# Per-sample pair sums on 32-row strips of TensorE in a fused recommender kernel

**Trace summary.** The page is one execution under the profiler, slowest core; times in us unless marked ns, Lnnn a source line. Parts: engine busy times, 40 slices in busy tenths (PEclk is TensorE's granted clock), DMA queues, the critical chain, the costliest instruction groups (busy, mean ns, idle before and its releaser), DMA issues.

```text
span 473.2 us, 7913 instructions
## 1 busy us (share of the span) xinstructions
PE 410.1 (87%) x2688; PEld 229.4 (48%) x2688; DVE 295.1 (62%) x465; ACT 285.7 (60%) x934; POOL 312.3 (66%) x324
## 2 busy tenths in 40 slices
PE   0007598779998999999999999999999999999987
PEld 0002233235554565556555465556555655556576
DVE  3416578658567776765666667777776566668430
ACT  0012077576576747776777647774777677764752
POOL 4777777777777777777777777777777777700000
PEclk9999599898999999999999999999999999999999
DMA  8585687778887888878788888888887888887000
GB/s 226 131 210 160 185 268 242 202 219 253 211 247 230 273 208 217 270 221 232 210 245 230 231 224 253 236 249 220 240 241 209 224 246 240 235 248 239 3 1 0
DMA packets 43934, 99.69 MB, mean 211 GB/s; under 512 B 9803, under 2 KB 21973, under 8 KB 43766
## 3 DMA queue, kind: packets, MB, share of 16 engines
q1 hardware_dynamic: 29090, 85.25, 59.9%
q0 software_dynamic: 10240, 5.26, 8.2%
q10 hardware_dynamic: 4564, 8.68, 6.9%
HBM read 90.76 MB, written 8.39 MB: 210 GB/s over the span
## 4 chain that ended last, share of the span: by engine, by line
POOL 62%; issue 20%; PE 9%; DMA 5%; ACT 2%; DVE 1%; SPq 1%; DVEq 0%
POOL gath L161 62%; PE bank_C L362 4%; PE bank_H L362 3%; DMA op<-xs_d 2%; DMA gath<-in_table,ids_sb 2%; PE bank_G L362 1%; DMA xs_d<-gath 1%; DMA base_sb<-in_base 1%; DVE z L210 1%; ACT pq L249 1%; ACT gq L249 1%; PE bank_T L369 0%; ACT xblk L249 0%; SPq L183 0%; DVE gq L229 0%
## 5 line engine op out<-in xcount | busy, mean ns | idle before, releaser
L161 POOL DMA_INDIRECT gath<-in_table,ids_sb x320 | 312.1, 975 | 102.2 <-issue 97.2
L210 DVE TENSOR_TENSOR z<-op 117x512 f32<-117x512 f32 x448 | 280.7, 697 | 143.7 <-DMA op<-xs_d 136.8
L362 PE MATMUL bank_H<-z,w1s 117*64 117x512 f32 x896 | 223.9, 624 | 52.0 <-DVE z L210 51.2
L362 PEld LDWEIGHTS bank_H<-z,w1s 117*64 117x64 f32 x896 | 56.5, 139 | 146.1 <-issue 97.3
L362 PEld LDWEIGHTS bank_G<-xblk,hx 128*103 128x103 f32 x512 | 67.3, 169 | 50.9 <-issue 26.8
L362 PE MATMUL bank_G<-xblk,hx 128*103 128x156 f32 x512 | 83.6, 307 | 0.4 <-DVE gq L229 0.4
L249 ACT ACTIVATE gq<-bank_G 39x156 f32<-39x156 f32 (+5 forms) x279 | 77.8, 279 | 3.2
L249 ACT ACTIVATE hx<-bank_T 128x512 f32<-128x512 f32 x31 | 18.7, 602 | 94.5 <-PE bank_T L369 94.5
L249 ACT ACTIVATE xblk<-bank_X 32x156 f32<-32x156 f32 x256 | 74.3, 290 | 2.2
L249 ACT ACTIVATE pq<-bank_G 64x240 f32<-64x240 f32 (+1 forms) x192 | 64.5, 336 | 4.3 <-PE bank_G L362 0.8
L362 PE MATMUL bank_C<-pq,w2f 128*128 128x128 f32 x320 | 37.7, 278 | 0.2 <-ACT pq L249 0.2
(11 more groups left out here) (22 smaller groups left out, 112.0 us busy)
## 6 DMA issues: line engine op xcount, KB each, us to landing
op<-xs_d SPq DMA_DIRECT2D x160, 468.0 KB
gath<-in_table,ids_sb POOLq DMA_INDIRECT x320
xh<-xs_d ACTq DMA_DIRECT2D x32, 156.0 KB
xs_d<-gath SPq DMA_DIRECT2D x32, 140.0 KB
xs_d<-gath SPq DMA_DIRECT2D x32, 100.0 KB
w2f<-in_w ACTq DMA_DIRECT2D x1, 1280.0 KB, 10.4
wt_sb<-in_wt ACTq DMA_DIRECT2D x1, 512.0 KB, 12.2
xs_d<-gath SPq DMA_DIRECT2D x32, 15.0 KB
```

Source lines behind the costliest of these rows:

```text
L161: pool.indirect_dma_start(out=gath[:, k % NG, j, :], out_offset=None, in_=table, in_offset=bass.IndirectOffsetOnAxis(ap=ids_sb[:, k, j:j + ...
L210: nc.vector.tensor_tensor(z[:, n, cols], op[:, k % NO, a, cols], op[:, k % NO, b, cols], ALU.mult).then_inc(s_z, 1)
L362: return nc.tensor.matmul(dst, lhsT, rhs, start=first, stop=last)
```

**Old kernel.**

| | us |
|---|---|
| median of 3 runs | 474.99 (473.85 to 478.32) |
| profiled execution, its own time | 475.04 |
| span of its profile | 473.2 |
| TensorE matmuls busy | 410.1 (87%) |
| TensorE weight loads busy | 229.4 (48%) |
| VectorE busy | 295.1 (62%) |
| ScalarE busy | 285.7 (60%) |
| GpSimd busy | 312.3 (66%) |

**Reference program.**

```python
def _cin_layer(h0, h, W):                      # W: (F0*Fi, K)
    Wr = W.reshape(F0, Fi, K)
    return jnp.einsum('bid,bjd,ijk->bkd', h0, h, Wr)

e = jnp.stack([tbl_f[ids[:, f]] for f in range(39)], axis=1)   # (1024, 39, 32)
conv1 = _cin_layer(e, e, W1)                   # W1: (39*39, 128)
hidden1, final1 = conv1[:, :64, :], conv1[:, 64:, :]
conv2 = _cin_layer(e, hidden1, W2)             # W2: (39*64, 128)
z = jnp.sum(jnp.concatenate([final1, conv2], axis=1), axis=2)  # (1024, 192)
h = jnp.concatenate([z, dense_ctx], axis=1)    # (1024, 208)
h = jnp.maximum(h @ W_top1 + b_top1, 0.0)      # 512
h = jnp.maximum(h @ W_top2 + b_top2, 0.0)      # 256
y = h @ W_top3                                 # 1
```

**Change tried.** The pair sums of each sample are now one matmul of 39 columns for hidden and one for x, on the 32 partitions (row strip) that hold its dimensions and on the column strips 0 to 63 and 64 to 102: 64 matmuls a step, 128 passes, each with its own stationary part. The samples on each row strip write a bank of their own, four banks in all, filled at once; the copies to `pq` and `gq` each take all 32 samples. `xblk` and its copies go, x is transposed into `bank_T` after the gram of the step before, and the order of samples in the gather is changed to match. The chunk's steps share one bank by column ranges, with other waits: ScalarE waits for all four dense-1 results at once. For the last chunk every result has a bank of its own.

```diff
...
     PL = len(SHIFTS)
     XH = 2 * F
     HXW = HID + F
-    FILLS = [(0, 3), (3, 6), (6, 8)]
-    NF = len(FILLS)
     FRESH = [(0, 1, 2), (), (), (3,), (), (), (4,)]
     TURN = max(first + (BLOCKS - 1) * step for first, step in SHIFTS)
...
         z = sb("z", [ROWS, NP, COLS])
         h_sb = sb("h_sb", [P, HALF])
         hx = sb("hx", [P, 2, TILES, HXW])
-        xblk = sb("xblk", [P, 2, TILES, G4, F])
         pq = sb("pq", [P, ILO, RING * G])
         gq = sb("gq", [GROWS, THIRD, RING * G])
...
         bank_H = [pb("bank_H0"), pb("bank_H1")]
         bank_T = pb("bank_T")
-        bank_X = pb("bank_X")
-        bank_G = [pb("bank_G0"), pb("bank_G1")]
-        bank_C = [pb("bank_C0"), pb("bank_C1")]
+        banks_G = ctx.enter_context(nc.psum_tensor("banks_G", [P, G4, 512], FP32))
+        bank_C = pb("bank_C")
         s_ids = sem("s_ids")
         s_w1 = sem("s_w1")
...
         block = ctx.enter_context(nc.Block())
+        def step_bank(c, n):
+
+            own = {1: bank_H[0], 2: bank_H[1], 3: banks_G[:, 0], 4: banks_G[:, 1], 5: banks_G[:, 2], 6: banks_G[:, 3], 7: bank_T}
+            if c == NCH - 1 and n in own:
+                return own[n][:, 0:CW]
+            if c == NCH - 2 and n == NM - 1:
+                return bank_T[:, 0:CW]
+            at = (0, 0, 0, 1, 2, 3, 0, 1, 0)[n] * CW
+            return bank_C[:, at:at + CW]
+
         def in_chunk(c):
             return c * CW % (RING * G), c * CW
+
+        def of_group(p0, p1, f0, f1):
+
+            return banks_G[p0:p1, :, 0:TILES * F].rearrange("p g (t f) -> p f g t", f=F)[:, f0:f1]
+
+        def in_samples(ring, k):
+
+            return ring[:, :, (k % RING) * G:(k % RING + 1) * G].rearrange("p f (g t) -> p f g t", g=G4)
         def write_rows(engine, k):
...
             def copy_hiddenT(k):
                 act.wait_ge(s_ht, k + 1)
                 if k >= 2:
-                    act.wait_ge(s_pg, NF * (k - 1))
+                    act.wait_ge(s_pg, k - 1)
                 copy(hx[:, k % 2, :, 0:HID].rearrange("p (g t) c -> p t g c", g=2),
                      bank_T[:, :].rearrange("p (t g c) -> p t g c", t=TH, g=2)).then_inc(s_hT, 1)
             def place_x(k):
                 act.wait_ge(s_xt, k + 1)
+                if k >= 2:
+                    act.wait_ge(s_pg, k - 1)
+                copy(hx[:, k % 2, :, HID:HXW].rearrange("p (h t) f -> p h t f", h=2),
+                     bank_T[:, 0:TH * XH].rearrange("p (t f h) -> p h t f", t=TH, h=2)).then_inc(s_xc, 1)
+
+            def copy_pg(k):
+                act.wait_ge(s_pg, k + 1)
                 if k == 0:
                     act.wait_ge(s_clear, 1)
-                if k >= 2:
-                    act.wait_ge(s_pg, NF * (k - 1))
-                src = bank_X[:, 0:TH * XH].rearrange("p (t f h) -> p t f h", t=TH, h=2)
-                for h in range(2):
-                    tiles = slice(h * TH, (h + 1) * TH)
-                    copy(hx[:, k % 2, tiles, HID:HXW], src[:, :, :, h])
-                    for g in range(G4):
-                        part = slice(g * D, (g + 1) * D)
-                        last = copy(xblk[part, k % 2, tiles, g, :], src[part, :, :, h])
-                last.then_inc(s_xc, 1)
-
-            def copy_pg(k):
-                for j, (t0, t1) in enumerate(FILLS):
-                    act.wait_ge(s_pg, NF * k + j + 1)
-                    if k == 0 and j == 0:
-                        act.wait_ge(s_clear, 2)
-                    if j == 0:
-                        if k >= RING:
-                            act.wait_ge(s_fin, NM * ((k - RING) // CHUNK) + 2)
-                    src = bank_G[(NF * k + j) % 2][:, 0:(t1 - t0) * G4 * F].rearrange("p (s f) -> p f s", f=F)
-                    cols = slice((k % RING) * G + t0 * G4, (k % RING) * G + t1 * G4)
-                    copy(pq[0:HID, :, cols], src[0:HID, 0:ILO])
-                    last = copy(pq[HID:P, 0:IHI, cols], src[0:HID, ILO:F])
-                    if k < NK - 1:
-                        for p0, n, i0 in GPACK:
-                            last = copy(gq[p0:p0 + n, :, cols], src[HID:HID + n, i0:i0 + THIRD])
-                    last.then_inc(s_pgc, 1)
+                if k >= RING:
+                    act.wait_ge(s_fin, NM * ((k - RING) // CHUNK) + 2)
+                copy(in_samples(pq[0:HID], k), of_group(0, HID, 0, ILO))
+                last = copy(in_samples(pq[HID:P, 0:IHI], k), of_group(0, HID, ILO, F))
+                if k < NK - 1:
+                    for p0, n, i0 in GPACK:
+                        last = copy(in_samples(gq[p0:p0 + n], k), of_group(HID, HID + n, i0, i0 + THIRD))
+                last.then_inc(s_pgc, 1)
             def finished(c, n):
-                act.wait_ge(s_fin, NM * c + n + 1)
-                return bank_C[(NM * c + n) % 2]
+                done = n + 1 if c == NCH - 1 else (1, 2, 6, 6, 6, 6, 8, 8, 9)[n]
+                act.wait_ge(s_fin, NM * c + done)
+                return step_bank(c, n)
             def end_conv2(c):
                 copy(c2_sb[:, :], finished(c, 0)[0:K2, 0:CW]).then_inc(s_fc, 1)
...
                         end_mlp1(c)
                     if k == MLP2_AT[c]:
                         end_mlp2(c)
+                    if k == MLP3_AT[c] and c >= NCH - 2:
+                        end_mlp3(c)
+
+            def among(k):
+                for c in range(NCH - 2):
                     if k == MLP3_AT[c]:
                         end_mlp3(c)
             load_x(0)
+            place_x(0)
+            load_x(1)
             for k in range(NK + 1):
                 if 0 < k < NK:
                     copy_hidden(k - 1)
                     copy_hiddenT(k - 1)
-                if k < NK:
-                    place_x(k)
                     if k + 1 < NK:
                         load_x(k + 1)
-                else:
+                    among(k)
+                if k == NK:
                     behind(NK)
                 if k > 0:
                     copy_pg(k - 1)
+                if 0 < k < NK:
+                    place_x(k)
                 if k < NK:
                     behind(k)
             behind(NK + 1)
...
             def transpose_hidden(k):
                 pe.wait_ge(s_h, k + 1)
+                pe.wait_ge(s_xc, k + 1)
+                for t in range(TH):
+                    last = nc.tensor.transpose(bank_T[:, t * P:(t + 1) * P], h_sb[:, t * P:(t + 1) * P], ident_f[:, :])
+                last.then_inc(s_ht, 1)
+
+            def transpose_x(k):
+                pe.wait_ge(s_xh[k % NO], 16 * (k // NO + 1))
                 if k > 0:
                     pe.wait_ge(s_hT, k)
                 for t in range(TH):
-                    last = nc.tensor.transpose(bank_T[:, t * P:(t + 1) * P], h_sb[:, t * P:(t + 1) * P], ident_f[:, :])
-                last.then_inc(s_ht, 1)
-
-            def transpose_x(k):
-                pe.wait_ge(s_xh[k % NO], 16 * (k // NO + 1))
+                    last = nc.tensor.transpose(bank_T[:, t * XH:(t + 1) * XH], xh[:, k % NO, t * P:(t + 1) * P], ident_f[0:XH, 0:XH])
+                last.then_inc(s_xt, 1)
+
+            def gram(k):
+                pe.wait_ge(s_hT, k + 1)
+                pe.wait_ge(s_xc, k + 1)
                 if k > 0:
-                    pe.wait_ge(s_xc, k)
-                for t in range(TH):
-                    last = nc.tensor.transpose(bank_X[:, t * XH:(t + 1) * XH], xh[:, k % NO, t * P:(t + 1) * P], ident_f[0:XH, 0:XH])
-                last.then_inc(s_xt, 1)
-
-            def gram(k, j):
-                t0, t1 = FILLS[j]
-                if j == 0:
-                    pe.wait_ge(s_hT, k + 1)
-                    pe.wait_ge(s_xc, k + 1)
-                if NF * k + j >= 2:
-                    pe.wait_ge(s_pgc, NF * k + j - 1)
-                if k == NK - 1 and j >= 2:
-                    pe.wait_ge(s_gqc, j - 1)
-                for n, t in enumerate(range(t0, t1)):
-                    last = matmul(bank_G[(NF * k + j) % 2][0:HXW, n * G4 * F:(n + 1) * G4 * F], hx[:, k % 2, t, :],
-                                  xblk[:, k % 2, t, :, :].rearrange("p g f -> p (g f)"))
+                    pe.wait_ge(s_pgc, k)
+                for t in range(TILES):
+                    for g in range(G4):
+                        part = slice(g * D, (g + 1) * D)
+                        for p0, p1 in [(0, HID), (HID, HXW)]:
+                            last = matmul(banks_G[p0:p1, g, t * F:(t + 1) * F], hx[part, k % 2, t, p0:p1], hx[part, k % 2, t, HID:HXW])
                 last.then_inc(s_pg, 1)
             def main(k, products):
...
             def copied(c, n):
                 if NM * c + n > 0:
                     pe.wait_ge(s_fc, NM * c + n)
-                return bank_C[(NM * c + n + 1) % 2]
             def conv2(c):
                 at, _ = in_chunk(c)
                 if c == 0:
                     pe.wait_ge(s_w2, 16)
-                bank = copied(c, -1)
-                pe.wait_ge(s_pgc, NF * CHUNK * (c + 1))
```

(83 more changed lines are left out.)

**Estimate beforehand.** TensorE was taken to bound the steady part, gathers close behind. Pair sums 0.95 us dearer less 0.3 us of waits, over 30 steps, add about 19 us; the end returns 4: 475 + 19 - 4, predicted 489 us, range 466 to 512.

**Effect.** Change in run time: +0.74%.

The changed kernel takes 481.67 us (median of 20 runs, 476.22 to 492.68) against 475.68 us before (20 runs, 473.54 to 478.32). The ratio is 1.0074 with a 95% interval of 1.0049 to 1.0100; it leaves out runs more than 1.5% above the fastest of the same kernel, seven of the changed one, which the two medians keep, and so is closer to 1 than their quotient. The kernel is slower by 0.7% in this ratio and by 1.3% in the medians, and its runs spread over 16 us instead of 5.

What follows compares the result with a forecast made beforehand.

Steps and rivals of the forecast that it cites:

- Where the limit lies: Steady part: TensorE limits, busy 97 to 99% at full clock, about 12.5 us a step; gathers close behind at 12.5 us.
- The cost of a pass: Pair sums on TensorE: 128 passes of 39 columns at 26 ns, 3.3 us a step, 0.95 us more than before.
- The sum: Whole kernel: 475 us plus 19 us for the steps less 4 us at the end, about 490 us; predicted 489 us.
- Rival of the prediction: Pair sums: at 18 ns a pass or less gathers alone pace the kernel, about 468 us; faster by over 1% got 0.32.
- Waits on ScalarE: Between dense-layer banks: TensorE's waits on ScalarE's copies, some 0.3 us a step, go; ScalarE's saved copies count for nearly nothing.
- The end: Last dense layers: own banks and no waits between fills give back about 4 us.

Runs made afterwards that it cites:

- filler pass: Kernel before with 56 tiny matmuls a step of 8 moving columns added ahead of each gram, results unused: 544.94 us, ratio 1.1441.

**Why the prediction was wrong: a slower kernel, but not for the reason given.**

The main cause of the outcome is that TensorE runs out of instructions. The change makes the pair sums cheaper on TensorE, but with 256 instructions a step in place of 32. The packets that bring them arrive late beside the heavy loads of the planes: 16.1 us of waits for issue, and 23.9 us at half clock, most of it right behind such waits, cancel the gain and more. Taking most of the plane traffic away left 1.2 us of these waits and made the changed kernel 465.2 us, faster than the old one under the same cut (468.6 us); halving the gram's instructions left 0.2 us and gave 471.5 us, against 481.7 us for the change and 475.7 us before.

- **Where the limit lies: right in the main.** TensorE was said to bound the steady part, with the gathers close behind at 12.5 us a step. In the changed kernel without its starvation (half the gram's instructions, or light loads) TensorE waits for `z`, the data of its products, 32 or 29 times, where it does so 11 times in the kernel before and in the change, and the chain of work that ended last goes through the gathers for 66 or 65% of the span, against 18% in the change as it is: the gathers take over at once. In the kernel before it is 62%, so there they set the pace about as much as TensorE.
- **The cost of a pass: the step that failed.** A pass of the pair sums was put at 26 ns, from a floor of 22 ns for streaming in two column strips, so that the gram would take 3.3 us a step, 0.95 us more. Undisturbed it takes 1.87 us, 14.6 ns a pass, and 1.42 us, 11 ns, once the gathers have ended. That is 0.5 to 0.9 us less than the 2.36 us of before, not 0.95 us more. Over the kernel the pair sums gave back 15 us where 28 us more were forecast (0.95 us for each of 30 steps). The sum said that four row strips take "some" off and gave it no number; together with the two column strips they took it below the floor. Four row strips with hidden and x in one stationary part of 103 columns took 24.8 ns a pass (1.59 us for 64). The Trainium skill, page "TensorE: Matmul & The Clock Gate", section "Part 3: Packing small matmuls", says that matmuls on different row groups run at the same time in one array; the passes of 11 and 14.6 ns, below the 22 ns that streaming one after the other was put at, agree with it.
- **What was left out: the supply of instructions.** The prediction took weight loads and issue as a cost of each pass. The real cost is a burst: 256 instructions, as many as one packet brings, run in 1.87 us, and a packet needs 0.9 to 1.6 us for its transfer alone and another 1.4 to 1.7 us until TensorE goes on. The Trainium skill, page "Runtime: NRT & Kernel Launch", section "Instruction fetch mechanics", says that instructions are refilled in 16 KiB blocks of 256 and that crossing a block is mostly hidden. The 49 packets for 12,544 passes and loads agree with the blocks; that it is mostly hidden holds for the kernel before and for half the instructions, and not here, where nine waits of 1.6 us on average end behind a packet.
- **The clock was not in the sum.** A wait can be dearer than it looks, and four of the nine were: behind one of 1.67 us 12 passes took 4.49 us, where they take 2.79 us at full clock. By estimate 23.9 us at half clock lose about 12 us of work.
- **Rival of the prediction.** It said that at 18 ns a pass or less the gathers alone pace the kernel and it takes 468 us. The condition came true and the time did not; with the starvation taken away by light loads it was 465.2 us; light loads speed up the kernel before as well (468.6 us), so only the direction of this is evidence.
- **Waits on ScalarE: right.** TensorE's waits between the dense-layer banks were put at 0.3 us a step and were to go. They were 7.9 us in seven waits, and are gone from the steady part. ScalarE lost 122 us of work, 285.7 to 163.6, and nothing of it can be seen in the time.
- **The end.** The new banks for the last dense layers were to give back 4 us. From the first product of the last step to the end it took 32.8 us before (from 440.40 us) and 30.7 us after (from 451.97 us): 2.1 us back.
- **The sum.** The 489 us forecast, some 14 us slower, was more than twice the 6 us by which the medians differ. By the ratio of 1.0074 the change lies within 1%, which was given a chance of 0.14. That the kernel came out slower at all was luck: a loss that the prediction did not name outweighed a gain that it took for a loss.

Taken apart by time on TensorE, from a group's start to the next instruction and without idle time, the two profiled executions, 9.5 us apart, show where it went. The pair sums take 62.7 us instead of 78.1 us. TensorE is idle 10.4 us longer (16.1 us of waits for issue, less most of the waits on ScalarE), and the products with W1, which the half clock slows, take 6.3 us more. The prediction also left out the transposes: with the same instructions but hidden and x no longer one behind the other they take 33.2 us instead of 27.8 us, and 33.0 us with half the gram's instructions too. Why they do was not tried. The half clock's share of the loss is an estimate only: no run had the waits without it.

**What to carry to other kernels.**

Splitting a matmul into many tiny ones has two prices: passes, which side by side on row and column strips can be cheap (11 to 14.6 ns here), and instructions, which must be fetched while the data DMAs run. Count the instructions in the densest stretch against the time between two instruction packets, and look for waits for "issue" on the matmul side that end shortly behind a packet. Where they show, take the split with fewer instructions even if the passes are wider: here the four row strips without the column split were the fastest form with full loads.

**What the runs showed of the hardware.**

- Beside about 0.85 of DMA load TensorE starved at 256 instructions of gram a step, and at a DMA share of 0.29 nearly not at all, with the same instructions. The waits ended 1.4 to 1.7 us after the packet had landed, not at its landing.
- The same 128 passes took 1.87 us or more while GpSimd gathered and 1.42 us after the last gather, at full clock in both, and with light loads too (1.94 and 1.49 us in the timeline with the end of the last pass). What of the gathers costs these 3.5 ns a pass stays open.
- A pass of 39 columns with its weight load took 11 to 15 ns on four row strips and two column strips. A filler pass of only 8 columns, on one row strip and two column strips, took 16.7 ns (1.87 us for 112), and one of 39 columns on four row strips, but with a single stationary part of 103 columns, 24.8 ns. So a pass on both kinds of strips is cheap, and fewer columns alone did not make it cheaper; what each kind of strip brings was not tried apart.
